# Making x1 between Max and MaxIndex of layer 1's choice of experts

### What is the reference?

```python
x = x + _L0_ffn_ref(_L0_cond_ref(x, cond_128, ...), W_base, b_base, W_router, A, B)
x = x + _L1_ffn_ref(_L1_cond_ref(x, cond_128, ...), W_base, b_base, W_router, A, B)

# _L0_cond_ref: grouped convolution over 512 positions (9 taps, 4 groups) plus a bias per sample
# _L1_cond_ref: a 32 x 32 channel mixing matrix per sample plus a bias
# both feed-forward layers, over tokens of 512 features:
base = xf @ W_base.T + b_base
logits = xf @ W_router.T
rw, sel = jax.lax.top_k(logits, TOP_K)
rw = jax.nn.softmax(rw, axis=-1)
onehot = jax.nn.one_hot(sel, NUM_EXPERTS)
w = jnp.einsum('tk,tke->te', rw, onehot)
h = jnp.einsum('td,erd->ter', xf, A)
lora = jnp.einsum('ter,te,eor->to', h, w, B) * SCALING
return base + lora
```

### What does the change do?

In each step of the pipeline VectorE no longer makes x1 behind the whole choice of layer 1, but inside it, behind the Max and ahead of the wait for `top` and of MaxIndex. The start and the end of the kernel, which are written out separately, keep their order.

```diff
-            def choose(y, t):
+            def choose(y, t, between=None):
...
                 held()
                 v.max(top[y][:, :], logits).then_inc(s["top"][y], 1)
+                if between:
+                    between()
                 dve.wait_ge(s["top"][y], t + 1)
                 held()
                 link(v.max_index(top_i[y][:, :], top[y][:, :], logits))
...
                 turned_hw(0, t)
-                choose(1, t - 1)
-                middle(t)
+                choose(1, t - 1, between=lambda: middle(t))
                 gate(1, t - 1)
```

### Where does the old version spend its time?

How to read it: one execution, slowest core, us unless ns; L and a number is a source line. 1 busy time by engine, 2 the same in 40 slices (tenths; PEclk the granted TensorE clock), 3 DMA queues, 4 the chain that set the end, 5 groups by cost and what they waited for, 6 DMA issues and landing times.

```text
span 379.7 us, 8431 instructions
## 1 busy us (share of the span) xinstructions
PE 369.9 (97%) x2649; PEld 361.5 (95%) x2649; DVE 205.7 (54%) x834; ACT 125.3 (33%) x372; POOL 173.2 (46%) x144
## 2 busy tenths in 40 slices
PE   7969999999999999999999999999999999999996
PEld 5569999999999999999999999999999999999995
DVE  3547655556455555645555554555555454555545
ACT  2544333233233323323332332333233233223331
POOL 5247643543453454355345435534543553454450
PEclk9969999999999999999999999999999999999999
DMA  8938445443434434343453434344333434433101
GB/s 270 390 131 228 146 125 154 128 125 116 146 124 124 152 124 117 123 147 124 124 152 124 115 120 148 127 124 151 125 120 115 143 128 129 150 126 110 55 29 56
DMA packets 41051, 51.91 MB, mean 137 GB/s; under 512 B 7184, under 2 KB 23344, under 8 KB 41040
## 3 DMA queue, kind: packets, MB, share of 16 engines
q1 hardware_dynamic: 40368, 51.26, 42.4%
q10 hardware_dynamic: 672, 0.52, 0.4%
HBM read 34.70 MB, written 17.06 MB: 136 GB/s over the span
## 4 chain that ended last, share of the span: by engine, by line
PE 94%; DMA 4%; DVE 1%; ACT 0%; issue 0%; SPq 0%; DVEq 0%; ACTq 0%
PE ps_out L425 36%; PE ps_out L439 24%; PE ps_out L462 12%; PE ps_conv L378 8%; PE ps_mix L476 8%; PE ps_conv L383 4%; DMA y_scratch<-y 2%; DMA x_first<-in_x_phase 1%; PE ps_t L448 1%; PE ps_out L448 1%; DVE y_first L909 0%; ACT mix_nat L598 0%; DVE y_first L895 0%; DVE y L895 0%; PE ps_t L523 0%
## 5 line engine op out<-in xcount | busy, mean ns | idle before, releaser
L425 PE MATMUL ps_out<-wa,yT 128*128 128x392 f32 x756 | 154.7, 352 | 0.0
L425 PEld LDWEIGHTS ps_out<-wa,yT 128*128 128x128 f32 x756 | 130.8, 189 | 1.9
L439 PE MATMUL ps_out<-wb,yT 128*128 128x256 f32 x756 | 103.0, 286 | 0.0
L439 PEld LDWEIGHTS ps_out<-wb,yT 128*128 128x128 f32 x756 | 94.4, 189 | 0.0
L1006 POOL TENSOR_TENSOR yT<-y_raw,yT 128x512 fp32r<-128x512 f32 x31 | 40.0, 1292 | 95.6 <-ACT yT L598 95.6
L1017 POOL TENSOR_TENSOR base_bias<-passed,bias 128x512 f32<-128x512 f32 x31 | 40.0, 1291 | 91.5 <-ACT passed L649 91.5
L462 PE MATMUL ps_out<-lb_w,hwT 128*128 128x256 f32 x384 | 57.2, 285 | 4.1 <-ACT hwT L598 4.1
L462 PEld LDWEIGHTS ps_out<-lb_w,hwT 128*128 128x128 f32 x384 | 52.6, 190 | 4.8 <-issue 4.1
L1012 POOL TENSOR_TENSOR xb<-x_tok,bias 128x512 f32<-128x512 f32 x32 | 41.7, 1303 | 3.2 <-DMA bias<-in_bias 3.2
L598 ACT ACTIVATE hwT<-ps_t 128x128 fp32r<-128x128 f32 x34 | 9.5, 278 | 101.8 <-PE ps_t L448 101.8
L833 DVE MAX8 top<-ps_out 128x8 f32<-128x8 f32 x64 | 10.9, 170 | 57.9 <-issue 56.6
(11 more groups left out here) (101 smaller groups left out, 341.0 us busy)
## 6 DMA issues: line engine op xcount, KB each, us to landing
x_raw<-in_x_phase SPq DMA_DIRECT2D x30, 384.0 KB, 3.1
x_tok<-in_x_tok SPq DMA_DIRECT2D x32, 256.0 KB, 2.6
out<-res SPq DMA_DIRECT2D x31, 256.0 KB, 2.0
y_scratch<-y SPq DMA_DIRECT2D x30, 256.0 KB, 2.2
y_raw<-y_scratch SPq DMA_DIRECT2D x30, 256.0 KB, 2.6
wa_raw<-in_wa SPq DMA_DIRECT2D x2, 784.0 KB, 8.4
wb_raw<-in_wb SPq DMA_DIRECT2D x2, 512.0 KB, 8.5
x_first<-in_x_phase SPq DMA_DIRECT2D x2, 384.0 KB, 6.8
```

Of the source, the lines that this page charges most:

```text
L425: last = mm(out_banks(y, t)[:, 0, 0:AR + DH], features(y, t, dp)[:, k, :], wa[y][:, wp, k, :], start=(n == 0 and k == 0), stop=(n == len(S ...
L439: last = mm(out_banks(y, t)[:, 1, OUT], features(y, t, dp)[:, k, :], wb[y][:, wp, k, :], start=(n == 0 and k == 0), stop=False, skip_group ...
```

### What were the times without the change?

| what | value |
|---|---|
| median time | 381.44 us |
| profiled execution, span | 379.7 us |
| TensorE matmul busy | 369.9 us (97%) |
| TensorE weight load busy | 361.5 us (95%) |
| VectorE busy | 205.7 us (54%) |
| ScalarE, GpSimd busy | 125.3 us (33%), 173.2 us (46%) |
| chain that ended last | PE 94%, DMA 4%, DVE 1% |
| longest waits of TensorE | 4.1 us in two places, for hwT; 1.5 us once, for zeros |

### What was predicted before the run?

TensorE was taken as the bound, with a hidden wait for x1: 29 steps at 0.08 us make 2.3 us, cut to 2.1, so 381.4 - 2.1 = 379.3 us, expected between 378.5 and 381.5 us.

### Did it help?

Run time went down by 0.6%.

The changed kernel takes 379.27 us in the median of four runs (378.67 to 380.2), against 381.26 us (381.0 to 381.6, four runs) before. The ratio is 0.994, with a 95% interval of 0.9925 to 0.9955: the kernel is faster by about 2.0 us.

The account below looks back on a forecast made before the run.

Parts of the forecast that it names:

- What bounds the kernel: Whole kernel: TensorE, busy 97% of the span, with one hidden hold at each step's end, 0.08 to 0.09 us.
- Which wait: Layer 0's next first product: its first weight load waits for x1's end; loads 0.20 us apart, elsewhere 0.11 us.
- How much earlier x1 would be: VectorE, after layer 0's last product: x1 starts near 204.3, ends near 205.0 us, some 0.35 us earlier.
- What comes late instead: MaxIndex and comparison follow x1, so layer 1's hw slips by 0.1 to 0.3 us, on no path that counts.
- the way to a slower kernel: x1 waits ahead of MaxIndex, TensorE waits for hw: 0.05 us in 29 steps, 382.9 us; slower by over 0.2%: 0.07.
- The sum: 29 hand-overs at 0.08 us give 2.3 us, less a little for shorter or replaced waits: 381.4 - 2.1 = 379.3 us.
- The likeliest miss: At layer 0's next first product, the draining matmul absorbs the late weight load; nothing changes (within 0.2%: 0.29).

### Why was the prediction right?

The cause of the gain is a wait of TensorE for the end of x1 (layer 0's result with its residual, made by VectorE), hidden in the busy shares. In 27 of the 29 changed steps the first weight load of layer 0's next first product stood 0.08 us too late, because VectorE was still reading, for x1, the bank that the product writes. The change ends x1 0.45 us earlier against TensorE's work, and the steps went from 11.114 to 11.034 us. That it is this wait and nothing else in the order is shown by undoing the earliness alone. With VectorE held ahead of x1 by a memset of 568 columns on a tile that nothing reads, in the new order, the kernel took 0.9996 times the time of before (0.9981 to 1.0012), while such a memset of 512 columns directly behind x1 left the ratio at 0.9938, as good as the change.

- **What bounds the kernel.** The prediction took TensorE as the bound, with one hidden hold at the end of each step. Right: matmuls are recorded as busy without a break between 61 and 348 us in both kernels, and yet one of them is 0.080 us per step slower. The busy time does not show a wait of this size, as the drawn ends of the matmuls cover it; the starts of the weight loads do. The Trainium skill, page "Perfetto Trace Analysis", section "Per-instruction lifecycle", says that a matmul's end in the profile is an estimate from its size, not an observation. The trace agrees in this, in the kernel before, where the product behind x1 begins:

```profile
205.18 0.40 PE L439 MATMUL ps_out<-wb,yT 128*128 128x256 f32 x2
205.42 0.41 PE L425 MATMUL ps_out<-wa,yT 128*128 128x392 f32 x1
```

The two last matmuls of the product ahead are drawn to 205.58 us, 0.16 us past the start of the next one, though the weight load of that one had waited. So no idle time is left between them.

- **Which wait.** The prediction read it from 0.05 us between x1's end and the load, and from a distance of 0.20 us to the load ahead where another change of product has 0.11 us. Right: without the wait the distance here is 0.12 us, and the better sign was that the 0.05 us is the same in each of the 27 steps, 0.052 to 0.053 us.
- **How much earlier x1 would be.** Foretold were about 0.35 us, with 0.1 us for the signal of layer 0's last product. It was 0.45 us: x1 starts 0.04 us after the modelled end of that product, not 0.14 us. This term was mis-sized without effect, as 0.08 us is all that there was to win: with x1 between MaxIndex and the comparison, ending only 0.24 us ahead of the load instead of 0.42 us, the kernel had the same ratio, 0.9938.
- **What comes late instead.** Layer 1's hw, the hidden values times the gates of the chosen experts, was to slip by 0.1 to 0.3 us, and this was to be free. Free it was, but the slip was put too high. Measured against the time at which TensorE's load is wanted, the start of hw went from 0.36 us behind it (205.67 against 205.19 + 0.12 = 205.31 us) to 0.41 us (205.35 against 204.94 us), a slip of 0.05 us, since the same work stands between Max and hw in either order (1.68 us from the start of the one to the start of the other before, 1.73 us now). Another 0.5 us of VectorE's time between x1 and MaxIndex cost nothing either; hw was then done 1.7 us ahead of its turn. So the way to a slower kernel that the prediction named, by TensorE waiting for hw, is not there.
- **The sum.** The prediction took 0.08 us in 29 steps, 2.3 us, and cut this to 2.1 us for steps in which the wait is shorter; measured 2.0 us in the medians. The cut was right: the last two of the 29 hand-overs had no wait before the change either. In the next to last the distance was 0.12 us already, and in the last x1 had ended 3.6 us ahead of the load. 27 x 0.080 = 2.2 us, and the 0.2 us between this and the medians is less than the width of the interval (0.0030 of 381 us, 1.1 us).
- **The likeliest miss,** that the late load is absorbed by the draining matmul, is refuted by size: 0.567 us more of distance cost 0.560 us per step, with 1024 columns of memset ahead of x1, and at the small end 0.087 us less of distance gave 0.080 us.

### What carries over to other kernels?

When an engine seems busy all the time, look at the starts of TensorE's weight loads where one product follows another: a distance larger than the usual one, with a constant small time from another engine's end to it, is a wait that the list of waits can miss, and here it was paid in full. Put what releases a bank first on the engine that reads it, ahead of work that has slack. Once it is in time, making it still earlier brings nothing; so work that is to be added belongs behind it.

### What did the runs show of the hardware?

- A wait for VectorE shows in TensorE's matmul records late and short. With x1 held up by 1024 columns of memset, the loss was 0.560 us per step, 16.2 us in all, and the profile gave the matmuls 7.9 us of idle time; at 0.08 us per step it gave none. In one step with 0.64 us of wait the matmuls' idle time was 0.36 us. Of the missing 0.28 us, 0.16 us is the last matmul ahead, drawn 0.28 us long where starts follow at 0.12 us; the other 0.12 us is that the first matmul behind the wait starts together with its weight load (both at 213.46 us), and not 0.12 us after it, as in the changed kernel (204.94 and 205.06 us).
- From x1's end on VectorE to the start of TensorE's weight load that waits for it went 0.052 to 0.053 us in each of the 27 steady steps before the change. It had looked like a rough 0.05 us in one step.
- VectorE was about 0.1 us late in the first of the three unrolled steps of a loop round when a memset was added. With 512 columns ahead of x1 the distances were 0.21 to 0.24 us there and 0.12 us in the other two; with 512 columns behind x1, x1 ended about 0.34 us ahead of the load there and 0.42 us in the other two. VectorE is late there already at the bias addition ahead of Max, and so ahead of the step's own memset: with 512 columns ahead of x1 that addition had 0.34 us of idle time in front of it, against 0.22 us in the next step of the same kernel and in the changed one. With x1 merely moved behind MaxIndex, nothing added, the lateness is absent. What in the round does this was not tried.
- Going from 512 to 568 columns of memset ahead of x1 made the wait 0.05 us longer (mean distance 0.164 to 0.213 us) and the step 0.06 us longer (11.065 to 11.127 us). The ratio went from 0.9958 to 0.9996, each against the kernel before on its own chip. So 0.05 us of VectorE's time per step shows in the total if it stands ahead of x1, and 0.48 us directly behind x1 doesn't.
